# Cross attention: the last query tile of 64 rows laid over both halves of the partitions

**Profile.** The page is one execution under the profiler, slowest core; times in us unless marked ns, Lnnn a source line. Parts: engine busy times, 40 slices in busy tenths (PEclk is TensorE's granted clock), DMA queues, the critical chain, the costliest instruction groups (busy, mean ns, idle before and its releaser), DMA issues.

```text
span 603.0 us, 10894 instructions
## 1 busy us (share of the span) xinstructions
PE 589.5 (98%) x3498; PEld 520.7 (86%) x3498; DVE 475.6 (79%) x1044; ACT 405.4 (67%) x1082; POOL 409.6 (68%) x468
## 2 busy tenths in 40 slices
PE   8999999999999999999999999999999999999997
PEld 7788978999789898899878988798878988888886
DVE  4767987778977789768888688876897688887884
ACT  3767777667667677757766677665776577666771
POOL 5186555976688675875759766696658966696770
PEclk9999999999999999999999999999999999999999
DMA  6125677766447853688534334325423443221421
GB/s 186 43 54 132 127 149 150 183 176 128 101 98 141 181 121 82 97 150 185 125 64 98 119 92 86 77 71 139 86 68 82 103 124 90 58 70 43 63 67 46
DMA packets 152266, 64.19 MB, mean 106 GB/s; under 512 B 135494, under 2 KB 149522, under 8 KB 152210
## 3 DMA queue, kind: packets, MB, share of 16 engines
q1 hardware_dynamic: 151922, 62.51, 46.7%
q10 hardware_dynamic: 288, 0.98, 0.5%
HBM read 27.15 MB, written 11.93 MB: 65 GB/s over the span
## 4 chain that ended last, share of the span: by engine, by line
PE 71%; DVE 18%; ACT 6%; issue 2%; DMA 2%; POOL 1%; SPq 0%; DVEq 0%; ACTq 0%
PE tbank L828 11%; PE pv L906 8%; PE pv L908 8%; PE pv L907 8%; PE ring L698 8%; PE ring L699 7%; PE ring L700 7%; DVE mx L1077 6%; DVE wt_lo L1217 6%; PE ring L917 5%; ACT weights L949 3%; ACT wt_hi L1044 2%; DMA turned<-joined 2%; DVE wt_hi L1229 1%; PE ring L739 1%
## 5 line engine op out<-in xcount | busy, mean ns | idle before, releaser
L1077 DVE TENSOR_REDUCE mx<-ring 128x1 f32<-128x512 f32 (+1 forms) x309 | 192.8, 653 | 70.0 <-PE ring L700 68.5
L949 ACT ACTIVATE weights<-ring,neg_max 128x512 f32<-128x512 f32 (+1 forms) x309 | 200.5, 661 | 44.3 <-DVE neg_max L1081 43.4
L1044 ACT ACTIVATE wt_hi<-tbank 128x512 fp32r<-128x512 f32 (+1 forms) x219 | 126.2, 576 | 128.9 <-PE tbank L828 84.9
L612 POOL COPY joined<-turned 128x768 uint16<-128x768 uint16 x124 | 126.8, 1060 | 53.2 <-DMA turned<-joined 53.2
L1217 DVE TENSOR_TENSOR wt_lo<-tbank,wt_hi 128x512 fp32r<-128x512 f32 (+3 forms) x219 | 131.7, 613 | 28.7 <-ACT wt_hi L1044 28.5
L620 POOL TENSOR_TENSOR wt_lo<-joined,wt_hi 128x384 fp32r<-128x384 f32 x124 | 114.3, 943 | 47.9 <-DVE wt_hi L1229 34.2
L604 POOL COPY joined<-weights 128x768 uint16<-128x768 uint16 x124 | 100.3, 832 | 54.8 <-ACT weights L949 49.5
L698 PE MATMUL ring<-ctxT_hi,q_hi 128*128 128x512 f32 (+1 forms) x309 | 133.4, 432 | 0.3 <-ACT weights L949 0.3
L828 PEld LDWEIGHTS tbank<-ident,weights 128*128 128x128 f32 (+1 forms) x803 | 94.6, 140 | 41.8 <-issue 18.0
L828 PE MATMUL tbank<-ident,weights 128*128 128x128 f32 (+1 forms) x803 | 124.8, 271 | 4.3 <-DVE wt_lo L1217 3.7
L906 PE MATMUL pv<-wt_hi,ctx_hi 128*128 128x384 f32 (+1 forms) x341 | 124.0, 364 | 1.0 <-DVE attended L1117 1.0
(11 more groups left out here) (133 smaller groups left out, 605.4 us busy)
## 6 DMA issues: line engine op xcount, KB each, us to landing
q_hi<-q_store_hi SPq DMA_DIRECT2D x28, 200.0 KB, 2.5
q_lo<-q_store_lo SPq DMA_DIRECT2D x28, 200.0 KB, 2.6
ctx_in<-in_ctx_dram SPq DMA_DIRECT2D x7, 704.0 KB
recip_rows<-recip_line SPq DMA_DIRECT2D x24, 192.0 KB, 3.7
q_store_hi<-stage SPq DMA_DIRECT2D x16, 200.0 KB, 2.8
q_store_lo<-stage SPq DMA_DIRECT2D x16, 200.0 KB, 4.0
q_store_hi<-stage SPq DMA_DIRECT2D x16, 150.0 KB, 3.0
q_store_lo<-stage SPq DMA_DIRECT2D x16, 150.0 KB, 3.3
```

The lines of the kernel that those rows point to most:

```text
L612: pool.tensor_copy(words.rearrange("p (k h) -> p h k", h=2), source[:, :, :].rearrange("p (h s) r -> p h (s r)", h=2)).then_inc(joined_don ...
L949: done = act.activation(weights[:, t % 2, START[c]:START[c] + WIDTH[c]], src[:, 0:WIDTH[c]], ACT.Exp, bias=neg_max[:, t:t + 1], accum_out= ...
L1044: act.activation(wt_hi[g % 2][:, CS * c:CS * c + CS, at:at + r], tbank[k % TBANKS][:, :, 0:r], ACT.Copy).then_inc(wt_hi_done, 1)
L1077: dve.tensor_reduce(mx[:, t, c:c + 1], src[:, 0:WIDTH[c]], AX.X, ALU.max).then_inc(chunk_max, 1)
```

**Starting point.**

| | before |
|---|---|
| median of 3 runs | 604.98 us |
| profiled execution, its own time | 604.8 us |
| its span in the profile | 603.0 us |
| TensorE (PE) busy | 589.5 us, 98% |
| VectorE (DVE) busy | 475.6 us, 79% |
| ScalarE (ACT) busy | 405.4 us, 67% |
| GpSimd (POOL) busy | 409.6 us, 68% |
| chain that ended last | PE 71%, DVE 18%, ACT 6%, issue 2%, DMA 2%, POOL 1% |

**Task.**

```python
qh = (q @ W_qs).reshape(B, Lq, N_HEAD, K_DIM)
kh = (k @ W_ks).reshape(B, k.shape[1], N_HEAD, K_DIM)
vh = (v @ W_vs).reshape(B, v.shape[1], N_HEAD, V_DIM)
attn = jnp.einsum('bqhd,bkhd->bhqk', qh, kh) / temperature
attn = jax.nn.softmax(attn, axis=-1)
out = jnp.einsum('bhqk,bkhd->bqhd', attn, vh).reshape(B, Lq, N_HEAD * V_DIM)
out = out @ fc_w + fc_b
x = out + residual        # then layer norm with ln_g, ln_b
# q: 8 x 100 x 128, k = v: 8 x 1444 x 128, float32, N_HEAD = 16, K_DIM = V_DIM = 64
```

**Change tried.** The last tile's 64 query rows are placed twice as rows of one 128-row problem: lower 64 partitions against the keys of slots 0 to 5, upper 64 against those of slots 6 to 11. The two halves are accumulated into one PSUM tile by query blocks padded with zero columns, six matmuls of 256 columns for each chunk in place of three of 512 (420 in the last). Each chunk is then turned in two transposes of 128 rows in place of four of 64. Maximum and sum of a row lie in two partition halves and are brought together by small VectorE operations; the queries of the last tile have places of their own, so their block is loaded, copied and rounded in two pieces; `zeros` shares the memory of `y`. The waits on turned chunks of the last tile follow the new order of slots.

```diff
+    def folded_keys(h, c):
+
+        start = min(P * (FOLD_SLOTS * h + 2 * c), K - FOLD_WIDTH)
+        return slice(start, start + FOLD_WIDTH)
+
+    def query_places(n):
+
+        some = range(QB * n, min(QB * n + QB, ROWS - FOLD))
+        places = [(slice(some.start, some.stop), slice(0, len(some)))]
+        return places + ([(slice(ROWS, ROWS + FOLD), slice(len(some), QB))] if len(some) < QB else [])
+
+    def folded_chunks(c):
+
+        return min(c + 2, CHUNKS)
...
-        zeros = sb("zeros", [P, P])
...
+        q_hi = sb("q_hi", [P, ROWS + 2 * FOLD], F32R)
+        q_lo = sb("q_lo", [P, ROWS + 2 * FOLD], F32R)
...
+                    for there, some in query_places(n):
+                        part = slice(QB * n + some.start, QB * n + some.stop)
+                        sp.dma_start(q[:, there].bitcast(F32), store[bass.ds(b - 1, 1), :, part].rearrange("b p q -> p (b q)"))\
+                          .then_inc(q_loaded[n], 16)
...
+                if folded(t):
+
+                    o = dst[:, 0:FOLD_WIDTH]
+                    for h, lhs in enumerate((slice(ROWS, ROWS + P), slice(ROWS - FOLD, ROWS + FOLD))):
+                        keys = folded_keys(h, c)
+                        pe.matmul(o, q_hi[:, lhs], ctxT_hi[:, parity, keys], start=(h == 0), stop=False)
+                        pe.matmul(o, q_hi[:, lhs], ctxT_lo[:, parity, keys], start=False, stop=False)
+                        done = pe.matmul(o, q_lo[:, lhs], ctxT_hi[:, parity, keys], start=False, stop=(h == 1))
+                    done.then_inc(scores_ready, 1)
+                    return
...
-                    for i in range(CS):
+                    for i in range(2 if folded(t) else CS):
                         s = CS * c + i
-                        r = rows(t) if i else P
-                        if s < FULL:
-                            done = pe.transpose(dst[:, i, 0:r], weights[0:r, t % 2, keys_of(s)], ident[0:r, 0:r])
+                        if folded(t):
+
+                            done = pe.transpose(dst[:, i, :], weights[:, t % 2, keys_of(2 * c + i)], ident[:, :])
+                        elif s < FULL:
+                            done = pe.transpose(dst[:, i, :], weights[:, t % 2, keys_of(s)], ident[:, :])
                         else:
-                            done = pe.transpose(dst[0:STACK, i, 0:r], weights[0:r, t % 2, P * FULL:P * FULL + STACK],
-                                                ident[0:r, 0:r])
+                            done = pe.transpose(dst[0:STACK, i, :], weights[:, t % 2, P * FULL:P * FULL + STACK],
+                                                ident[:, :])
                     done.then_inc(wt_ready, 1)
...
+            def exp_folded(src, b, t, c):
+
+                at = FOLD_WIDTH * c
+                if c < CHUNKS - 1:
+                    done = act.activation(weights[:, t % 2, at:at + FOLD_WIDTH], src[:, 0:FOLD_WIDTH], ACT.Exp,
+                                          bias=neg_max[:, t:t + 1], accum_out=row_sum[:, t, c:c + 1])
+                else:
+                    low, up, new = slice(0, FOLD), slice(FOLD, P), P + REST
+                    act.activation(weights[low, t % 2, at:at + FOLD_WIDTH], src[low, 0:FOLD_WIDTH], ACT.Exp,
+                                   bias=neg_max[low, t:t + 1], accum_out=row_sum[low, t, c:c + 1])
+                    act.activation(weights[up, t % 2, at:at + new], src[up, FOLD_WIDTH - new:FOLD_WIDTH], ACT.Exp,
+                                   bias=neg_max[up, t:t + 1], accum_out=row_sum[up, t, c:c + 1])
+
+                    again = src[up, FOLD_WIDTH - REST:FOLD_WIDTH].rearrange("p (a k) -> p a k", a=1)
+                    done = act.activation(weights[up, t % 2, at + new:at + new + 2 * REST]
+                                          .rearrange("p (a k) -> p a k", a=2), again.broadcast_to([FOLD, 2, REST]),
+                                          ACT.Exp, bias=neg_max[up, t:t + 1])
+                done.then_inc(exp_done, 1)
...
-                            act.activation(wt_hi[g % 2][:, CS * c:CS * c + CS, at:at + r],
-                                           tbank[k % TBANKS][:, :, 0:r], ACT.Copy).then_inc(wt_hi_done, 1)
+                            if folded(t):
+                                halves_of = wt_hi[g % 2][:, :, at:at + r].rearrange("p (h s) r -> p h s r", h=2)
+                                act.activation(halves_of[:, :, 2 * c:2 * c + 2, :],
+                                               tbank[k % TBANKS][:, 0:2, :].rearrange("p s (h r) -> p h s r", h=2),
+                                               ACT.Copy).then_inc(wt_hi_done, 1)
+                            else:
+                                act.activation(wt_hi[g % 2][:, CS * c:CS * c + CS, at:at + r],
+                                               tbank[k % TBANKS][:, :, 0:r], ACT.Copy).then_inc(wt_hi_done, 1)
...
-                dve.tensor_reduce(mx[:, t, c:c + 1], src[:, 0:WIDTH[c]], AX.X, ALU.max).then_inc(chunk_max, 1)
+                width = FOLD_WIDTH if folded(t) else WIDTH[c]
...
+                if folded(t):
+
+                    dve.tensor_reduce(fold_max[:, :], mx[:, t, :], AX.X, ALU.max, negate=True)\
+                       .then_inc(fold_max_ready, 1)
+                    dve.wait_ge(fold_max_ready, b + 1)
+                    dve.tensor_copy(fold_swap[0:FOLD, :], fold_max[FOLD:P, :]).then_inc(fold_swapped, 1)
+                    dve.tensor_copy(fold_swap[FOLD:P, :], fold_max[0:FOLD, :]).then_inc(fold_swapped, 1)
+                    dve.wait_ge(fold_swapped, 2 * b + 2)
+                    dve.tensor_tensor(neg_max[:, t:t + 1], fold_max[:, :], fold_swap[:, :], ALU.min)\
+                       .then_inc(max_ready, 1)
+                    return
...
+                if g == NG - 1:
+
+                    last = slice(TILES - 1, TILES)
+                    dve.tensor_copy(fold_sum[:, :], total[FOLD:P, last]).then_inc(fold_sum_moved, 1)
+                    dve.wait_ge(fold_sum_moved, b + 1)
+                    dve.tensor_tensor(total[0:FOLD, last], total[0:FOLD, last], fold_sum[:, :], ALU.add)\
+                       .then_inc(fold_sum_ready, 1)
+                    dve.wait_ge(fold_sum_ready, b + 1)
...
+                        dve.wait_ge(wt_hi_done, turned(b, kind, k + 1))
+                        if folded(t):
+                            for h in range(2):
+                                first_slot = FOLD_SLOTS * h + 2 * c
+                                n = min(2, FULL - first_slot)
+                                part, some = slice(first_slot, first_slot + n), slice(FOLD * h, FOLD * h + r)
+                                done = dve.tensor_tensor(wt_lo[g % 2][:, part, at:at + r],
+                                                         tbank[k % TBANKS][:, 0:n, some],
+                                                         wt_hi[g % 2][:, part, at:at + r].bitcast(F32), ALU.subtract)
+                            if n < 2:
+                                both = wt_hi[g % 2][LOW, FULL, at:at + r]
+                                done = dve.tensor_tensor(both, tbank[k % TBANKS][LOW, n, some], both.bitcast(F32),
+                                                         ALU.subtract)
+                            done.then_inc(wt_lo_done, 1)
+                            return
```

More of the change, by code:

```diff
@@ L52 @@
 PARTS = 4
+FOLD = 64
+FOLD_SLOTS = SLOTS // 2
+FOLD_WIDTH = 2 * 128
 PS = SLOTS // PARTS
@@ L112, in cross_attention, with folded @@
     NC = CHUNKS * TILES
+    assert rows(TILES - 1) == FOLD and FOLD_SLOTS == 2 * CHUNKS and FOLD_WIDTH >= P + REST
+    def folded(t):
+        return t == TILES - 1
+    def folded_keys(h, c):
[7 more added lines that the diff above has]
+        return min(c + 2, CHUNKS)
     def by_dma(kind):
@@ L232, in cross_attention @@
         ctxT_lo = sb("ctxT_lo", [P, 2, K], F32R)
-        q_hi = sb("q_hi", [P, TILES * P], F32R)
-        q_lo = sb("q_lo", [P, TILES * P], F32R)
+        q_hi = sb("q_hi", [P, ROWS + 2 * FOLD], F32R)
+        q_lo = sb("q_lo", [P, ROWS + 2 * FOLD], F32R)
         weights = sb("weights", [P, 2, P * SLOTS])
@@ L245, in cross_attention @@
         total = sb("total", [P, TILES])
+        fold_max, fold_swap = sb("fold_max", [P, 1]), sb("fold_swap", [P, 1])
+        fold_sum = sb("fold_sum", [FOLD, 1])
         recip = sb("recip", [P, TILES])
@@ L270, in cross_attention @@
         rows_in = sb("rows_in", [Q, 3, P])
+        zeros_at = nc.sbuf_base
         y = sb("y", [Q, P])
+        zeros = nc.alloc_sbuf_tensor_at("zeros", [P, P], F32, offset=zeros_at)
         y_sum, neg_mean, squares = sb("y_sum", [Q, 1]), sb("neg_mean", [Q, 1]), sb("squares", [Q, 1])
@@ L302, in cross_attention @@
         max_ready = sem("max_ready")
+        fold_max_ready, fold_swapped = sem("fold_max_ready"), sem("fold_swapped")
+        fold_sum_moved, fold_sum_ready = sem("fold_sum_moved"), sem("fold_sum_ready")
         exp_done = sem("exp_done")
@@ L480, in load_queries @@
```

(48 more changed lines are left out.)

**After the run.** New time over old: 1.0022, so close to no change.

The changed kernel took 606.33 us (median of 21 runs, 604.92 to 607.40), the kernel before, beside it, 604.78 us (21 runs, 604.25 to 606.02). The ratio is 1.0022, with a 95% interval of 1.0015 to 1.0028: slower by 0.9 to 1.7 us. The profiled execution took 607.27 us itself, with a span of 605.6 us, and is thus one of the longer ones.

The account below looks back on a forecast made before the run. The prediction took VectorE, not TensorE, to bound the turn between batches: 605.0 us, plus 2.1 us over seven turns, less 0.8 us in the last batch, gives 606.3 us, with a range of 603.0 to 608.3 us.

Parts of the forecast that it names:

- VectorE, not TensorE, paces the turn between batches: At the turn between batches VectorE was to set the pace; TensorE, nominally full, waits 0.34 us for it and 0.29 us for ScalarE.
- two transposes of 128 rows take 0.18 us against 0.53 us for four of 64: Last tile's transposes on TensorE: saving 0.35 us a chunk, 1.05 us a batch.
- six 256-column score matmuls cost 0.15 us more than three of 420: Last tile's scores on TensorE: about equal to three of 512 columns; TensorE's net gain about 0.9 us a batch.
- TensorE's saving turns into waiting in all seven turns and only the last batch keeps 0.8 us: TensorE's gain, about 0.9 us a batch, was to be lost at the turns; the last batch, without a turn, may keep 0.8 us.
- the next tile's maximum comes some 0.3 us later in each turn: VectorE's delay of the next batch's first tile, and with it TensorE's restart: plus 2.1 us over seven turns.
- The shorter chunk maxima: VectorE's second and third chunk maxima shrink by about 0.45 us, but scores arrive 0.15 us later: some 0.2 us won.
- the split low half: The first low half on VectorE, made in two pieces, was to add 0.1 us.
- The sum: Whole kernel: 605.0 us plus 2.1 us for seven turns, less 0.8 us in the last batch, gives 606.3 us.

**Why the prediction was right.**

The forecast of 606.3 us met the measured 606.33 us, and the mechanism it named, that VectorE's small operations delay the turn from one batch to the next by more than TensorE's savings give back, was shown. That the number met to a few hundredths is partly luck: terms were off both ways and cancelled, and two losses that it did not foresee are in the measured time.

The main cause is the exchange of the maxima between the two halves of the partitions, which puts three more small dependent VectorE operations ahead of the last tile's exponentials in every batch. Put alone into the unfolded kernel, it raised the time from 604.56 to 609.25 us; taken out of the folded kernel, it lowered it from 606.33 to 601.69 us. Each beside its own runs of the kernel before, the folding without the exchange gains 2.9 us and the exchange costs 4.4 to 4.7 us, so that 1.5 to 1.8 us are left as the loss; 1.6 us was measured between the medians.

**That VectorE, not TensorE, paces the turn between batches: right.** With four of VectorE's operations near the turn cut from 128 to 8 columns a slot, the unfolded kernel fell from 604.74 to 601.08 us and TensorE's wait before the last tile's third round of transposes was gone, though TensorE is busy 98% of the span. In the changed kernel TensorE was busy 5 us less, and that wait grew from 0.3 to 1.18 us in six of the seven turns.

**That two transposes of 128 rows take 0.18 us against 0.53 us for four of 64, and that six 256-column score matmuls cost 0.15 us more than three of 420: right.** The timeline shows 0.16 us for the pair, and for the six score matmuls up to the next transpose 0.79 us (304.95 to 305.74 us), where three of 420 columns took 0.66 us. The four were one transpose of 128 rows and three of 64, and the kernel before loaded no weights for 0.28 us between them:

```profile
306.32 0.14 PEld L828 LDWEIGHTS tbank<-ident,weights 128*128 128x128 f32 x1
306.74 0.26 PEld L828 LDWEIGHTS tbank<-ident,weights 64*128 64x128 f32 x3 [0.28 <-issue]
```

The Trainium skill, TensorEngine Tiling (Array Packing), section Key Properties, says that changing the tiling mode drains TensorE; that 0.28 us gap agrees with it.

**That TensorE's saving turns into waiting in all seven turns and only the last batch keeps 0.8 us: too harsh.** With two transposes a chunk as the only edit, the kernel took 602.19 us beside 604.74 us. Three turns kept nothing, as foreseen, but the 2nd, 3rd and 7th kept 0.4 us each, the first 0.9 us and the last batch 1.2 us. In the kernel before, only the 4th to 6th turns had TensorE's weight loads waiting for ScalarE after the maximum, 0.28 to 0.29 us; the turn near 235 us, which the prediction took to look the same, had no such wait. In the others the third round's transposes lay on the way to the end.

**That the next tile's maximum comes some 0.3 us later in each turn: undersized.** In five of the seven turns it came 0.5 us later (some 11.33 us after the maximum of tile 11, the last full tile, instead of 10.83 us); in the fourth the slow operation made it 1.1 us, and in the first it came earlier. Two terms make this up. The exchange alone delays the maximum by 0.56 us, where 0.45 us was put down. The shorter chunk maxima, less the split low half, were to bring 0.1 us; without the exchange the folded kernel's maximum was 0.06 us earlier than before the change, the third chunk maximum waiting 0.20 us for its scores.

**The sum.** Predicted: 0.3 us in each of seven turns, 2.1 us, less 0.8 us in the last batch. In the profiled execution the seven turns cost 2.1 us too, but not evenly: 0.1 us each in the 2nd, 3rd and 7th, where the exchange's 0.55 us met a saving of 0.4 us, 0.5 us each in the 5th and 6th, where nothing was saved, 1.1 us in the 4th, of which 0.6 us is one slow operation (below), while the 1st gained 0.4 us. The last batch saved 1.0 us. That gives +1.1 us, and +0.5 us without the slow operation, against 1.6 us between the medians (0.9 to 1.7 us by the interval of the ratio). The profiled execution lost two more parts. One is 0.8 us in its first 8 us, which also befalls kernels without the change. The other is 0.6 us in the second batch behind its turn, 0.4 us of it right behind a place where ScalarE waited for a DMA to store queries; before and after:

```profile
95.98 0.42 ACT L970 ACTIVATE stage<-ring 128x300 fp32r<-128x300 f32 x1 [1.32 <-DMA q_store_lo<-stage]
```

```profile
98.10 0.42 ACT L1040 ACTIVATE stage<-ring 128x300 fp32r<-128x300 f32 x1 [3.03 <-DMA q_store_lo<-stage]
```

This wait was 2.35 to 3.03 us in the profiles of all four folded kernels and 1.16 to 1.32 us in those of the four unfolded ones, but only the changed kernel's profile shows a loss of 0.4 us behind it, the others 0.2 us or less; no run tested why. With these parts 2.5 of the 2.6 us by which the profiled span grew are accounted for. How often the slow operation and the loss in the second batch fall into other executions was not measured, so that about 1 us of the 1.6 us between the medians is not assigned for certain.

**What the prediction left out** is that the exchange also holds ScalarE back. With VectorE relieved, the changed kernel (599.67 us) was only 1.4 us faster than the unfolded one relieved in the same way (601.08 us); with the exchange out as well it took 596.73 us, and TensorE's wait before the third round fell from 0.60 to 0.31 us. VectorE's wait for ScalarE's copies behind the last tile's exponentials stayed at 0.65 us.

**What to carry to other kernels.**

An engine that is 98% busy can still be waiting where it counts: before counting a saving on it, find the stretch in which it will fall, and see in the timeline what the engine waits for next; here 2.5 us of some 8 us came through. Halving the size of operations pays less than it seems when joining the halves puts short dependent operations on the path, since each cost almost 0.2 us here though it handled one to three elements per partition, and the delay is passed to every engine that reads the result. When one bottleneck is lifted, look for the queue that stood just behind it before crediting the whole gain.

**What the runs showed of the hardware.**

**Short VectorE operations.** A copy of 64x1, a reduction of 128x3 and a minimum of 128x1 all took 0.15 to 0.16 us and, each waiting for the one before, started 0.18 to 0.19 us apart; a 128x256 reduction from PSUM took 0.42 us. The Trainium skill, VectorE: DVE Perf Modes, section on the TRN2 errata, says that operations with a source in SBUF pay a fixed extra latency per instruction. These durations, alike for one and three elements, are in keeping with a fixed cost; no run here has the same small operation with its source in PSUM.

**A VectorE operation that waits for GpSimd in mid-flight.** The exchange's minimum took 0.16 us in most turns, but 0.79 us in one turn of the changed kernel, 0.39 us in the same turn of the changed kernel with VectorE relieved, and 0.65 us in the last batch of the kernel with the exchange alone. All three times GpSimd was in the second of two operations. GpSimd and VectorE in the timelines of the changed kernel, first that turn, then the next one:

```profile
305.75 1.98 POOL L654 TENSOR_TENSOR wt_lo<-joined,wt_hi 128x384 fp32r<-128x384 f32 x2
306.95 0.79 DVE L1166 TENSOR_TENSOR neg_max<-fold_max,fold_swap 128x1 f32<-128x1 f32 x1
...
376.04 1.02 POOL L654 TENSOR_TENSOR wt_lo<-joined,wt_hi 128x384 fp32r<-128x384 f32 x1
378.29 0.16 DVE L1166 TENSOR_TENSOR neg_max<-fold_max,fold_swap 128x1 f32<-128x1 f32 x1
```

And in the kernel with the exchange alone:

```profile
587.37 1.98 POOL L622 TENSOR_TENSOR wt_lo<-joined,wt_hi 128x384 fp32r<-128x384 f32 x2
588.72 0.65 DVE L1090 TENSOR_TENSOR neg_max<-fold_max,fold_swap 128x1 f32<-128x1 f32 x1
```

In the changed kernel with VectorE relieved:

```profile
301.57 1.97 POOL L654 TENSOR_TENSOR wt_lo<-joined,wt_hi 128x384 fp32r<-128x384 f32 x2
303.18 0.39 DVE L1166 TENSOR_TENSOR neg_max<-fold_max,fold_swap 128x1 f32<-128x1 f32 x1
```

The minimum ends at 307.74, 589.37 and 303.57 us, GpSimd's pair of operations at 307.73, 589.35 and 303.54 us; where GpSimd had ended at 377.06 us, the minimum took 0.16 us. The copies beside it, with one input, stayed at 0.15 us in the same turn. The Trainium skill, SBUF — State Buffer, section SBUF: two separate sides, says that a VectorE operation with two SBUF inputs and a GpSimd operation that reads SBUF exclude each other for a whole instruction. The three ends agree with that; no run moved GpSimd's work to test it.

**A start at two paces.** Four equal transposes soon after the start took 0.60 us in the profiled execution of before and 1.06 us in that of after (TensorE's timeline of each), with the same number of warming matmuls ahead of them.

```profile
5.65 0.60 PE L732 MATMUL ring<-ident,wk_in 128*128 128x128 f32 x4
```

```profile
5.74 1.06 PE L776 MATMUL ring<-ident,wk_in 128*128 128x128 f32 x4
```

The granted clock is given as 1.00 for 5 to 8 us in both. The same four took 0.60 us in the changed kernel without the exchange and 1.06 us in the unfolded one with two transposes a chunk, so this does not go with the change. In the three profiles with 1.06 us the first batch's tile 11 maximum ended at 79.92 to 80.17 us, in the other five at 79.05 to 79.51 us.
